# Two tiles each for the keys, the half-head queries and the context rows of a decoder layer, with rewritten orders for its first and last groups

## The chip, the cores and the metric

The kernel runs on one core of one Trainium2 chip. It is written against the engines themselves: TensorE (PE), VectorE (DVE), ScalarE (ACT), GpSimd (POOL) and SyncE (SP, whose queue issues the transfers). The metric is the device time of one execution in microseconds.

## The reference, cut to what matters

One pre-LayerNorm decoder layer in f32 on 64 sequences of 64 tokens with 128 features: causal self-attention with 16 heads of 64, cross-attention to a context of the same shape with 16 heads of 8, and a feed-forward layer of 16 routed experts (top 4 of 16, chosen within 2 of 4 groups) and one shared expert of inner size 96.

```
x = x + attn(layernorm(x))                    # q,k,v: 128 -> 16 x 64; softmax(q k / 8), causal; / 8; @ v; @ proj
x = x + xattn(layernorm(x), ctx, ctx)         # q from x, k and v from ctx; 16 heads of 8; @ Wo.T
h = layernorm(x)
combine = top4(sigmoid(h @ gate_w.T) + bias)  # weights of the chosen experts, normalised, x 2.5
hact = silu(h @ w1[e]) * (h @ w3[e]) * combine[:, e]
x = x + sum_e(hact[e] @ w2[e]) + shared(h)
```

## The kernel before

The 4096 tokens are cut into 16 groups of 256 (`GROUPS`). Each group passes through some 60 small steps, with these names: `a_*` is self-attention (`a_ln`, `a_norm`, `a_xT` the transposed rows, `a_qk` 0 to 7 the projections of queries and keys for two heads each, `a_v`, `a_s` scores and softmax, `a_t` transposed weights, `a_pv` the product with the values, `a_pr` the output projection), `b_*` is cross-attention (`b_ln` the load of the context rows, `b_xT` the transposes of normalised rows and context, `b_qk`, `b_kbd`, `b_v`, `b_s`, `b_t`, `b_pv`, `b_write` and `b_back` a round trip of the result through DRAM (`z_dram`) that rearranges it, `b_zt`, `b_o`), `c_*` is the feed-forward layer (`c_xT`, `c_lg`, `c_route`, `c_ct` the transposed expert weights, `c_cb` their broadcast through DRAM (`comb_dram`) into the tile CB, `c_gu` 0 to 12 the inner layer by blocks of 128 rows, `c_dn` 0 to 12 the outer, `c_out`). "name.n.g" is part n of step name for group g. A step has a part on each engine that takes part in it, and these meet at semaphores.

No scheduler runs: for every engine a table written by hand gives the order of its steps. `HEAD` holds the order for about the first five groups, `ORDERS` the order of one period of the steady part, in which steps of up to five groups stand mixed ("-k" is how many groups a step lags), `TAIL` the order from some steps of group 11 or 12 to the end. Each engine works strictly by its table, so that a step that waits holds all that stand behind it, on SyncE's queue too. `BANKS` assigns PSUM banks to the results.

What the change touches: the tiles `KT`, `QT` (keys and queries, transposed, for the 256 tokens of a group; 8 parts of 2 heads) and `cin` (context rows). ScalarE's `a_qk` (L842 and following) copies each part from PSUM into KT (L847) and QT (L848); part 0 of group g waits on `pe_as` until the scores of group g-1 (L627) are done. SyncE's `b_ln` (L505 to L508) loads group g's rows into cin once `pe_bxT` says that TensorE's b_xT of group g-1 has read the last. SyncE's `c_cb.0` waits for ScalarE's combT and writes it to comb_dram (L521); c_cb.1 to c_cb.4 wait until GpSimd is done with their part of CB and issue 6 transfers each (L532). `b_write` waits for VectorE's zc (L541), `b_back` for the write (L546). `w13_in` is a staging tile for expert weights in f32; VectorE makes `w_lo` from it (L1256) in the head, and it isn't read later. `NJ` is 8, `JU` 4, `NPAIR` 2, `TG` 256.

## Time and profile before

| | |
|---|---|
| median of 3 runs | 758.13 us (757.67 to 761.57) |
| the profiled execution | 757.59 us, span 755.4 us |
| mean granted clock of TensorE | 0.988 |
| busy: TensorE, its weight loads, VectorE, ScalarE, GpSimd | 95%, 87%, 80%, 59%, 40% |

The time counts all of an execution, the span only from the first to the last instruction. A busy share is an average over the head, where weights are loaded and only one group is under way, the steady part with five groups in it, and the tail, where the groups run out. Lines are those of the kernel before (L627 is its line 627).

### The profile page before, as it was taken

To read this page: it belongs to the slowest core of one execution; us is meant where nothing else is said; L and a number is where in the kernel's file an instruction comes from. 1 tells how busy PE (TensorE), PEld (TensorE's weight loads), DVE (VectorE), ACT (ScalarE), POOL (GpSimd) and SP (SyncE) were. 2 spreads that over 40 slices of the span, in tenths; PEclk is the share of its full clock that TensorE was granted. 3 is DMA by queue.
4 is the path that set the end of the run, shared out by engine and by line. 5 is a ranking of instruction groups with operands and counts; after the bars stand their busy time and mean duration, and the time that the engine had idled before them with its cause. 6 is when DMAs were issued, how large, how long until landed. Compare 5 with 4: busy or idle time off the path is not lost.

```text
span 755.4 us, 27397 instructions
## 1 busy us (share of the span) xinstructions
PE 715.8 (95%) x10980; PEld 657.4 (87%) x10980; DVE 604.0 (80%) x1738; ACT 442.9 (59%) x1078; POOL 299.9 (40%) x413
## 2 busy tenths in 40 slices
PE   5799999999999999999999999999999999988977
PEld 5577797989999998989999898998879999887877
DVE  3747698887887889798788979888868878868885
ACT  5467777567565665656567565756557464635322
POOL 1313404353533526253452626344162533524444
PEclk9899999999999999999999999999999999989999
DMA  9510201230231322123131212231131221222322
GB/s 199 162 29 3 37 14 47 70 96 17 40 91 23 87 40 60 54 48 83 23 97 30 70 45 54 76 65 31 40 83 37 56 83 10 64 61 64 84 84 71
DMA packets 124525, 45.88 MB, mean 61 GB/s; under 512 B 75248, under 2 KB 123504, under 8 KB 124272
## 3 DMA queue, kind: packets, MB, share of 16 engines
q1 hardware_dynamic: 124400, 44.14, 24.3%
q8 instruction: 87, 1.43, 0.8%
q14 instruction: 38, 0.31, 0.2%
HBM read 39.65 MB, written 4.46 MB: 58 GB/s over the span
## 4 chain that ended last, share of the span: by engine, by line
PE 69%; DVE 15%; issue 5%; POOL 4%; ACT 3%; DMA 1%; SPq 1%; POOLq 0%; DVEq 0%; ACTq 0%
PE PS L773 9%; PE PS L578 8%; PE PS L662 7%; PE PS L580 7%; PE PS L579 7%; PE PS L724 4%; PE PS L650 4%; PE PS L711 4%; PE PS L636 4%; POOL DA L1310 3%; DVE mxA L1029 2%; PE PS L627 2%; PE PS L702 2%; DVE HB L1182 2%; DVE HB L1184 2%
## 5 line engine op out<-in xcount | busy, mean ns | idle before, releaser
L1290 POOL TENSOR_TENSOR HB<-HB,CB 128x256 f32<-128x256 f32 x192 | 139.9, 732 | 239.1 <-DVE HB L1184 220.9
L950 ACT ACTIVATE HB<-PS 128x256 f32<-128x256 f32 (+1 forms) x208 | 79.0, 386 | 110.2 <-PE PS L773 71.9
L578 PE MATMUL PS<-x_hi,w_hi 128*128 128x256 f32 (+1 forms) x416 | 127.0, 305 | 0.1
L773 PE MATMUL PS<-w2s,HB 128*128 128x128 f32 (+1 forms) x832 | 121.0, 279 | 4.7 <-POOL HB L1290 4.3
L580 PE MATMUL PS<-x_lo,w_hi 128*128 128x256 f32 (+1 forms) x416 | 116.6, 280 | 0.0
L579 PE MATMUL PS<-x_hi,w_lo 128*128 128x256 f32 (+1 forms) x416 | 116.4, 280 | 0.0
L773 PEld LDWEIGHTS PS<-w2s,HB 128*128 128x128 f32 (+1 forms) x832 | 106.9, 191 | 10.2 <-POOL HB L1290 6.3
L1182 DVE SCALAR_TENSOR_TENSOR HB<-HB,PS 128x256 f32<-128x256 f32 (+1 forms) x208 | 85.4, 411 | 28.7 <-ACT HB L950 27.4
L1184 DVE SCALAR_TENSOR_TENSOR HB<-PS,HB 128x256 f32<-128x256 f32 (+1 forms) x208 | 88.2, 424 | 7.2
L1310 POOL TENSOR_TENSOR DA<-DA,rA 128x512 f32<-128x512 f32 x64 | 66.7, 1047 | 56.1 <-DVE rA L1052 55.0
L578 PEld LDWEIGHTS PS<-x_hi,w_hi 128*128 128x128 f32 (+1 forms) x416 | 78.1, 188 | 1.6 <-DVE DB L1033 0.4
L578 PE MATMUL PS<-xT_hi,wqk_hi 128*128 128x256 f32 x256 | 76.4, 299 | 3.0 <-DVE xT_lo L1023 1.7
L579 PEld LDWEIGHTS PS<-x_hi,w_lo 128*128 128x128 f32 (+1 forms) x416 | 78.3, 188 | 0.6
L580 PEld LDWEIGHTS PS<-x_lo,w_hi 128*128 128x128 f32 (+1 forms) x416 | 78.0, 187 | 0.0
L847 ACT ACTIVATE KT<-PS,bqk 128x256 f32<-128x256 f32 x128 | 63.0, 492 | 18.0 <-PE PS L580 17.4
L579 PE MATMUL PS<-xT_hi,wqk_lo 128*128 128x256 f32 x256 | 72.5, 283 | 0.0
L580 PE MATMUL PS<-xT_lo,wqk_hi 128*128 128x256 f32 x256 | 72.5, 283 | 0.0
L1271 POOL TENSOR_TENSOR rs<-ve,half 128x2 f32<-128x2 f32 x48 | 33.3, 695 | 93.5 <-DVE ve L1003 92.6
L848 ACT ACTIVATE QT<-PS,bqk 128x256 f32<-128x256 f32 x128 | 63.4, 495 | 0.0
L662 PE MATMUL PS<-wproj,zT 64*128 64x128 f32 x1024 | 61.5, 275 | 0.0
L662 PEld LDWEIGHTS PS<-wproj,zT 64*128 64x128 f32 x1024 | 58.4, 188 | 1.9 <-ACT zT L873 0.2
L578 PEld LDWEIGHTS PS<-xT_hi,wqk_hi 128*128 128x128 f32 x256 | 48.8, 191 | 4.4 <-issue 3.3
(136 smaller groups left out, 1614.3 us busy)
## 6 DMA issues: line engine op xcount, KB each, us to landing
CB<-comb_dram SPq DMA_DIRECT2D x128, 96.0 KB, 2.7
CB<-comb_dram SPq DMA_DIRECT2D x128, 64.0 KB, 2.6
CB<-comb_dram SPq DMA_DIRECT2D x128, 32.0 KB, 2.4
xin<-in_x SPq DMA_DIRECT2D x16, 128.0 KB, 2.4
cin<-in_ctx SPq DMA_DIRECT2D x16, 128.0 KB, 2.7
xres<-in_x_hba SPq DMA_DIRECT2D x32, 64.0 KB, 2.3
z_dram<-zc SPq DMA_DIRECT2D x32, 64.0 KB, 4.0
zr<-z_dram SPq DMA_DIRECT2D x32, 64.0 KB, 2.0
```

What stands on the lines that cost most here:

```text
L578: mm(o, w_hi, x_hi, start=True, stop=False)
L579: mm(o, w_lo, x_hi, start=False, stop=False)
L580: return mm(o, w_hi, x_lo, start=False, stop=True)
L662: last = mm(bank_of("a_pr", t)[:, 0:E], zT[d, r, :], wproj[d, r, :], start=(r == 0), stop=(r == NR - 1))
L773: last = mm(bank_of("c_dn", 0)[:, t * E:(t + 1) * E], HB[(NC * g + c) % 3][0:m, t * P:(t + 1) * P], w2s[0:m, c, :], start=(c == 0 and t == ...
L847: func(KT[:, j, :], b[:, TG:2 * TG], ACT.Identity, bias=bqk[:, 1, j:j + 1])
L848: func(QT[:, j, :], b[:, 0:TG], ACT.Identity, bias=bqk[:, 0, j:j + 1])\
L950: func(HB[(NC * g + c) % 3][0:m, :], bank_of("c_gu", c)[0:m, 0:TG], ACT.Tanh, scale=0.5)\
L1182: stt(hb, hb, 1.0, o[0:m, 0:TG], ALU.add, ALU.mult).then_inc(dve_p1, 1)
L1184: stt(hb, o[0:m, TG:2 * TG], 0.5, hb, ALU.mult, ALU.mult).then_inc(free("c_gu", c), 1)
L1290: nc.gpsimd.tensor_tensor(HB[(NC * g + c) % 3][:], HB[(NC * g + c) % 3][:], CB[:, c, :], ALU.mult)\
L1310: nc.gpsimd.tensor_tensor(D, D, rA[:, u, :].unsqueeze(2).to_broadcast([P, HU, SEQ]), ALU.mult)\
```

## The change

`KT` becomes two tiles, KT0 and KT1, by the parity of the group. `QT` is cut into halves of four parts: the first half has QT0 and QT1 in turns, the second QT2 for groups 0, 1 and all even ones, and for odd groups from 3 on the first 1024 columns of w13_in; `queries(x, g)` picks one. ScalarE's a_qk.0 therefore waits for the scores of group g-2, not g-1; a_qk.4 of groups 1 and 2, which share QT2 with the group before, still waits for the scores of g-1; a_qk.4 of group 3 waits for VectorE's use of w13_in. `cin` becomes cin0 and cin1 with a semaphore each, and `b_ln` of group g loads the rows of group g+1 (group 0 loads both). HEAD and TAIL are written anew for all five engines; ORDERS and BANKS are as they were. The code from HEAD's end on is shown whole, of the tables SyncE's two, TAIL's cut.

```diff
     "sync": """
-        a_ln.0.0 a_ln.0.1 b_ln.0.0 a_s.0.0 b_ln.0.1 a_s.0.1 a_ln.0.2 a_ln.0.3 b_write.0.0 b_write.1.0
...
+        b_ln.0.0 a_ln.0.0 a_ln.0.1 a_s.0.0 a_s.0.1 a_ln.0.2 a_ln.0.3 b_write.0.0 b_write.1.0 b_ln.0.1
+        b_ln.0.2 b_back.0.0 b_back.1.0 a_s.0.2 b_write.0.1 b_back.0.1 b_write.1.1 b_back.1.1 b_ln.0.3
...
     "sync": """
-        a_ln.0.12 a_ln.0.13 b_write.1.10 a_s.0.12 b_back.0.10 c_cb.0.9 b_ln.0.12 b_back.1.10 c_cb.1.9
-        a_ln.0.14 c_cb.2.9 b_write.0.11 a_s.0.13 c_out.0.8 c_cb.3.9 b_write.1.11 c_cb.4.9 b_back.0.11
-        b_ln.0.13 b_back.1.11 c_cb.0.10 c_cb.1.10 c_cb.2.10 c_out.0.9 c_cb.3.10 a_s.0.14 b_write.0.12
...
-        c_cb.1.15 c_cb.2.15 c_cb.3.15 c_cb.4.15 c_out.0.14 c_out.0.15""",
+        a_ln.0.12 b_ln.0.12 b_write.1.10 a_ln.0.13 a_s.0.12 b_back.0.10 b_back.1.10 c_cb.0.9 c_cb.1.9
+        a_ln.0.14 c_cb.2.9 c_cb.3.9 a_s.0.13 c_cb.4.9 c_cb.0.10 b_write.0.11 b_write.1.11 b_back.0.11
+        b_back.1.11 c_out.0.8 c_cb.1.10 c_cb.2.10 c_cb.3.10 c_out.0.9 b_write.0.12 b_write.1.12 c_cb.4.10
...
@@ -342,15 +341,19 @@
         xin, xres = [sb(f"xin{k}", [P, NPAIR, E]) for k in range(2)], sb("xres", [P, NPAIR, E])
         xh1, X1 = sb("xh1", [P, NPAIR, E]), [sb(f"X1_{k}", [P, NPAIR, E]) for k in range(2)]
         xT_hi, xT_lo = sb("xT_hi", [P, TG], F32R), sb("xT_lo", [P, TG], F32R)
-        QT = sb("QT", [P, NJ, TG])
-        KT = sb("KT", [P, NJ, TG])
+
+
+        QT = [[sb(f"QT{x}", [P, JU, TG])[:] for x in range(2)],
+              [sb("QT2", [P, JU, TG])[:],
+               w13_in[:].rearrange("p a n -> p (a n)")[:, 0:JU * TG].rearrange("p (j t) -> p j t", t=TG)]]
+        KT = [sb(f"KT{k}", [P, NJ, TG])[:] for k in range(2)]
         V = sb("V", [P, NPAIR, 2, NJ, DH])
         DA = [sb("DA0", [P, 512]), sb("DA1", [P, 512])]
         PTA, zT = [sb("PTA0", [P, 512]), sb("PTA1", [P, 512])], sb("zT", [P, NR, P])
         mxA = [sb("mxA0", [P, HU]), sb("mxA1", [P, HU])]
         smA, rA = sb("smA", [P, HU]), sb("rA", [P, NU, HU])
 
-        cin = sb("cin", [P, NPAIR, E])
+        cin = [sb(f"cin{k}", [P, NPAIR, E]) for k in range(2)]
         xh2, X1b = sb("xh2", [P, NPAIR, E]), sb("X1b", [P, NPAIR, E])
         X2 = [sb(f"X2_{k}", [P, NPAIR, E]) for k in range(3)]
         xcT = sb("xcT", [P, 2, TG])
@@ -388,7 +391,7 @@
 
         s_ident = sem("s_ident"); s_bqk = sem("s_bqk"); s_wv = sem("s_wv"); dve_wv = sem("dve_wv")
         s_wqk = [sem("s_wqk0"), sem("s_wqk1")]; s_w = sem("s_w"); s_mask = sem("s_mask"); s_wp = sem("s_wp"); s_w13 = sem("s_w13"); s_wrest = sem("s_wrest")
-        s_xin = [sem("s_xin0"), sem("s_xin1")]; s_xres = sem("s_xres"); s_ctx = sem("s_ctx"); s_out = sem("s_out")
+        s_xin = [sem("s_xin0"), sem("s_xin1")]; s_xres = sem("s_xres"); s_ctx = [sem("s_ctx0"), sem("s_ctx1")]; s_out = sem("s_out")
         act_w = sem("act_w"); dve_w = sem("dve_w"); pool_w = sem("pool_w")
         dve_mask = sem("dve_mask"); dve_bias = sem("dve_bias"); pool_bvp = sem("pool_bvp"); dve_wsum = sem("dve_wsum")
         act_w13 = sem("act_w13"); dve_w13 = sem("dve_w13")
@@ -431,6 +434,10 @@
         xr_g = x_hba.rearrange("(g j t c) e -> g t j c e", j=NPAIR * NJ, t=2, c=2 * NA)
         out_g = out.rearrange("(g j t c) e -> g t j c e", j=NPAIR * NJ, t=2, c=2 * NA)
 
+        def queries(x, g):
+
+            return QT[g % 2 if x == 0 or g > 1 else 0][x]
+
         def due(count):
 
             return count > 0
@@ -503,9 +510,13 @@
                     sp.dma_start(xin[(g + 1) % 2][:], x_g[g + 1]).then_inc(s_xin[(g + 1) % 2], 16)
 
             def b_ln(n, g):
-                if due(g):
-                    sp.wait_ge(pe_bxT, g)
-                sp.dma_start(cin[:], ctx_g[g]).then_inc(s_ctx, 16)
+
+                if g == 0:
+                    sp.dma_start(cin[0][:], ctx_g[0]).then_inc(s_ctx[0], 16)
+                if g + 1 < GROUPS:
+                    if due(g):
+                        sp.wait_ge(pe_bxT, g)
+                    sp.dma_start(cin[(g + 1) % 2][:], ctx_g[g + 1]).then_inc(s_ctx[(g + 1) % 2], 16)
 
             def a_s(u, g):
                 if u == 0:
@@ -625,7 +636,7 @@
                             for h2 in range(2):
                                 o, d = 64 * (h2 ^ x), slice(64 * h2, 64 * h2 + 64)
                                 last = mm(S[x][o:o + 64, jj * P + b2 * SEQ:jj * P + (b2 + 1) * SEQ],
-                                          QT[d, JU * x + jj, tok], KT[d, JU * x + jj, tok],
+                                          queries(x, g)[d, jj, tok], KT[g % 2][d, JU * x + jj, tok],
                                           start=False, stop=True, skip_group_check=True)
                 last.then_inc(pe_as, 1)
 
@@ -665,13 +676,13 @@
 
             def b_xT(n, g):
                 pe.wait_ge(ln_xh[1], g + 1)
-                pe.wait_ge(s_ctx, 16 * (g + 1))
+                pe.wait_ge(s_ctx[g % 2], 16 * (g // 2 + 1))
                 wait_banks(pe, g, [], [("b_xT", 0)])
                 o = bank_of("b_xT", 0)
                 for t in range(NPAIR):
                     tr(o[:, t * P:(t + 1) * P], xh2[:, t, :], ident[:])
                 for t in range(NPAIR):
-                    last = tr(o[:, TG + t * P:TG + (t + 1) * P], cin[:, t, :], ident[:])
+                    last = tr(o[:, TG + t * P:TG + (t + 1) * P], cin[g % 2][:, t, :], ident[:])
                 last.then_inc(pe_bxT, 1)
 
             def b_qk(n, g):
@@ -842,10 +853,14 @@
             def a_qk(j, g):
                 b = bank_of("a_qk", j)
                 act.wait_ge(pe_aqk, NJ * g + j + 1)
-                if j == 0 and due(g):
+                if j == 0 and due(g - 1):
+                    act.wait_ge(pe_as, NPAIR * (g - 1))
+                if j == JU and 0 < g < 3:
                     act.wait_ge(pe_as, NPAIR * g)
-                func(KT[:, j, :], b[:, TG:2 * TG], ACT.Identity, bias=bqk[:, 1, j:j + 1])
-                func(QT[:, j, :], b[:, 0:TG], ACT.Identity, bias=bqk[:, 0, j:j + 1])\
+                if j == JU and g == 3:
+                    act.wait_ge(dve_w13, 1)
+                func(KT[g % 2][:, j, :], b[:, TG:2 * TG], ACT.Identity, bias=bqk[:, 1, j:j + 1])
+                func(queries(j // JU, g)[:, j % JU], b[:, 0:TG], ACT.Identity, bias=bqk[:, 0, j:j + 1])\
                     .then_inc(free("a_qk", j), 1)
 
             def a_v(n, g):
```

SyncE near the end of group 10 (names: CB rows with c_cb, z_dram with b_write.0.11, xres with a_s.0.13, out with c_out.0.8). The kernel before, from the last transfers of c_cb.2.9 on:

```order
L532 DMA CB<-comb_dram 32x256
L532 DMA CB<-comb_dram 96x256
L541 DMA z_dram<-zc 128x16x8
L515 DMA xres<-in_x_hba 128x1x128 x2
L551 DMA out_0<-yo 16x8x128 x2
L532 DMA CB<-comb_dram 96x256
L532 DMA CB<-comb_dram 32x256
L532 DMA CB<-comb_dram 64x256 x2
L532 DMA CB<-comb_dram 32x256
L532 DMA CB<-comb_dram 96x256
```

The kernel after, from the last transfers of c_cb.2.9 on (the first of "96x256 x2" is its last, the second the first of c_cb.3.9):

```order
L543 DMA CB<-comb_dram 96x256 x2
L543 DMA CB<-comb_dram 32x256
L543 DMA CB<-comb_dram 64x256 x2
L543 DMA CB<-comb_dram 32x256
L543 DMA CB<-comb_dram 96x256
L526 DMA xres<-in_x_hba 128x1x128 x2
L543 DMA CB<-comb_dram 96x256
...
L532 DMA comb_dram<-combT 2x16x128
L552 DMA z_dram<-zc 128x16x8 x2
L557 DMA zr<-z_dram 128x128 x2
L562 DMA out_0<-yo 16x8x128 x2
```

The transfers of c_cb.3.9 moved ahead of z_dram, xres and the outputs; z_dram and zr of group 11 moved behind c_cb.4.9 and the comb_dram of group 10.

SyncE at the last load of context rows. Before, it is b_ln.0.15, behind the CB transfers of group 12:

```order
L532 DMA CB<-comb_dram 64x256 x2
L532 DMA CB<-comb_dram 32x256
L532 DMA CB<-comb_dram 96x256
L508 DMA cin<-in_ctx 128x2x128
L541 DMA z_dram<-zc 128x16x8 x2
L546 DMA zr<-z_dram 128x128 x2
```

After, it is in b_ln.0.14:

```order
L532 DMA comb_dram<-combT 2x16x128
L557 DMA zr<-z_dram 128x128
L519 DMA cin1<-in_ctx 128x2x128
L543 DMA CB<-comb_dram 96x256
L543 DMA CB<-comb_dram 32x256
L543 DMA CB<-comb_dram 64x256 x2
```

The load moved from behind the 24 CB transfers of group 12 to ahead of them.

TensorE in group 1 (L605 to L607 before and L616 to L618 after are a_v; L636 and L647 are a_t; L650 and L661 a_pv). Before:

```order
L619 MATMUL PS<-maskb,identb 64x512 x4
L627 MATMUL PS<-KT,QT 64x64 x32
L605 MATMUL PS<-wv_hi,xT_hi 128x512
L606 MATMUL PS<-wv_hi,xT_lo 128x512
L607 MATMUL PS<-wv_lo,xT_hi 128x512
L636 MATMUL PS<-ident,DA 128x128 x8
L605 MATMUL PS<-wv_hi,xT_hi 128x512
```

After:

```order
L630 MATMUL PS<-maskb,identb 64x512 x4
L638 MATMUL PS<-KT,QT 64x64 x32
L647 MATMUL PS<-ident,DA 128x128 x8
L616 MATMUL PS<-wv_hi,xT_hi 128x512
L617 MATMUL PS<-wv_hi,xT_lo 128x512
L618 MATMUL PS<-wv_lo,xT_hi 128x512
L616 MATMUL PS<-wv_hi,xT_hi 128x512
```

The eight transposes of a_t.0.1 and a_t.1.1 moved from between a_v.2.1 and a_v.3.1 to ahead of both.

## Rows read from the trace of the kernel before

**Rows 1.** The page: span, busy shares, one costly group, two kinds of transfer.
```profile
span 755.4 us, 27397 instructions
...
PE 715.8 (95%) x10980; PEld 657.4 (87%) x10980; DVE 604.0 (80%) x1738; ACT 442.9 (59%) x1078; POOL 299.9 (40%) x413
...
L847 ACT ACTIVATE KT<-PS,bqk 128x256 f32<-128x256 f32 x128 | 63.0, 492 | 18.0 <-PE PS L580 17.4
...
z_dram<-zc SPq DMA_DIRECT2D x32, 64.0 KB, 4.0
zr<-z_dram SPq DMA_DIRECT2D x32, 64.0 KB, 2.0
```

**Rows 2.** Windows: stretch, length, busy us of each engine, PEclk, DMA share, GB/s.
```profile
188.00:231.60 43.60, 43.18 (x693) 40.55 (x691) 36.48 (x109) 27.12 (x68) 18.72 (x26) 1.00 0.26 57
...
668.50:674.00 5.50, 4.92 (x71) 4.58 (x72) 0.59 (x3) 0.71 (x3) 0.88 (x2) 0.58 0.02 4
674.00:690.00 16.00, 15.31 (x137) 13.96 (x137) 13.40 (x38) 5.22 (x14) 8.72 (x13) 0.93 0.19 27
690.00:712.50 22.50, 20.47 (x218) 18.50 (x216) 20.19 (x61) 10.30 (x26) 9.28 (x13) 1.00 0.37 89
...
26.00:38.50 12.50, 9.39 (x155) 7.86 (x156) 8.59 (x17) 7.04 (x16) 2.76 (x3) 0.73 0.17 59
549.00:554.00 5.00, 4.83 (x80) 3.73 (x81) 1.41 (x3) 0.99 (x3) 4.64 (x7) 0.66 0.39 104
```

**Rows 3.** Waits of TensorE, 188.0 to 231.6: us, times, longest.
```profile
PE PS L636 <- POOL DA L1310: 0.4, 1, 0.4
```

**Rows 4.** Timeline of TensorE: start, us, what, [idle before].
```profile
187.78 2.05 PE L724 MATMUL PS<-Vc,PTB 128*64 128x18 f32 x64
...
190.00 1.10 PE L627 MATMUL PS<-KT,QT 64*64 64x64 f32 x64
...
549.17 0.71 PE L773 MATMUL PS<-w2s,HB 128*128 128x128 f32 x4 [2.33 <-POOL HB L1290]
...
551.43 1.92 PE L627 MATMUL PS<-KT,QT 64*64 64x64 f32 x64
...
669.08 0.42 PE L672 MATMUL PS<-ident,xh 128*128 128x128 f32 x2 [2.67 <-issue]
...
669.86 3.61 PE L724 MATMUL PS<-Vc,PTB 128*64 128x18 f32 x64
```

**Rows 5.** Timeline of VectorE (DVE) and ScalarE (ACT) at three places.
```profile
95.05 3.55 DVE L1256 TENSOR_TENSOR w_lo<-w_in,w_hi 128x3264 fp32r<-128x3264 f32 x1
...
106.36 0.52 ACT L847 ACTIVATE KT<-PS,bqk 128x256 f32<-128x256 f32 x1
...
673.51 0.36 DVE L1081 RECIPROCAL rB<-PS 128x32 f32<-128x32 f32 x1 [4.88 <-PE PS L724]
```

**Rows 6.** Chain of waits near 540 (start, us, what), and ScalarE's combT there.
```profile
537.59 0.43 DVE zc L1086
...
538.04 0.38 SPq L541
...
542.51 0.58 SPq L532
...
548.40 0.73 POOL HB L1290
...
546.38 0.24 ACT L943 COPY combT<-PS 32x128 f32<-32x128 f32 x1
```

**Rows 7.** Timeline of SyncE's queue in the tail.
```profile
652.10 14.26 SPq L532 DMA_DIRECT2D CB<-comb_dram  x24
666.41 0.43 SPq L508 DMA_DIRECT2D cin<-in_ctx  x1
```

**Rows 8.** Timeline of TensorE in the head and near the end.
```profile
57.10 0.65 PE L636 MATMUL PS<-ident,DA 128*128 128x128 f32 x4 [0.22 <-POOL DA L1310]
...
728.38 0.33 PE L756 MATMUL PS<-ident,wsel_w 128*128 128x128 f32 x1 [2.18 <-DVE wsel_w L1174]
```

## What the change will do to the time: the prediction

> **What bounds the kernel now.** I read the page's busy shares first: TensorE 95%, the next engine, VectorE, 80% [rows 1]. So the question for any edit is which of TensorE's idle stretches it closes. The windows say where those are. In the steady part a window of 43.60 us, the period of one group of tokens, holds 43.18 us of TensorE work [rows 2], and its waits are a single idle of 0.4 us, released by GpSimd's normalisation DA (L1310) [rows 3]. Nothing there can give more than 0.4 us a period. The rest of the idle time is at the two ends. In the last 220 us two waits stand out: 2.33 us at 549.17 (c_dn.6.9, released by GpSimd's HB) and 2.67 us at 669.08 (b_xT.0.15, "issue") [rows 4]. Behind each the granted clock is at half, 1.2 of 2.4 GHz: the 64 score products of L627 take 1.92 us where they take 1.10 in the steady part, and the 64 of L724 take 3.61 where they take 2.05 [rows 4]. The chain of waits says what stands behind the first, SyncE's queue what stands behind the second. The profiled execution took 757.59 us (span 755.4); the median of the runs is 758.13, 0.54 above. I sum against 757.59; the 0.54 is small against the range.
>
> **The doubled tiles by themselves: 0.** Before, ScalarE's a_qk.0.g writes the only KT and QT after group g-1's scores (L627). If that wait ever ended last, L847 would be idle on L627. It is idle 18.0 us, 17.4 of them on L580, the projection it copies [rows 1]: the wait removed costs nothing in this order. The new wait (a_qk.4.3 stands until VectorE has made w_lo from w13_in, whose space the second half of QT borrows in odd groups) is met too: w_lo is done at 95.05 + 3.55 = 98.6, a_qk.4.3 runs at 106.36, 7.8 us later [rows 5]. The two cin tiles remove nothing in the steady part either: its table is unchanged and no wait on cin is listed there [rows 3]. What second tiles do is permit other tables; HEAD and TAIL are rewritten for all five engines, and the sum is about these.
>
> **First place, near 540 us (c_cb.3.9).** The chain reads [rows 6]: VectorE's zc at 537.59, SyncE's z_dram at 538.04, then two xres and two outputs, and only at 542.51 the CB rows of c_cb.3.9; GpSimd's HB runs at 548.40 and c_dn.6.9 starts at 549.17 after its 2.33. In the changed order c_cb.3.9 stands straight behind c_cb.2.9 and ahead of z_dram, xres and the outputs. Even if it were issued no sooner than z_dram was, it would be 542.51 - 538.04 = 4.5 us earlier, more than 2.33; it should be far earlier, as it no longer stands for zc. So the wait goes. What is next late? The z_dram of group 11 now stands behind c_cb.0.10, which must wait for ScalarE's combT (c_ct.0.10), copied at 546.38 [rows 6] and some 2.5 earlier once the wait is gone. Near 544, then, z_dram 4.0 us to land and zr 2.0 [rows 1] with issues between them: zr is there near 551.3. b_zt.0.11 comes some 3 us of TensorE work after the old c_dn.6.9, near 552.4 by my estimate. That cover is thin, 1 us. I take -2.33. The half clock behind it: the window 549 to 554 has a mean clock of 0.66, 5.0 x 0.34 = 1.7 us lost [rows 2]. I expect it to go with the idle ahead of it: together -4.0, bounds -2.3 (the clock falls all the same) and 0 (zr takes its place in full).
>
> **Second place, 652 to 690 us (b_ln.0.15).** SyncE issues the 24 CB transfers of group 12 in one row, 14.26 us from 652.10, and cin only behind them, at 666.41 [rows 7]; b_xT.0.15 has been idle for 2.67 when it starts at 669.08. In the new order ctx[15] is issued by b_ln.0.14 ahead of these transfers. Its tile cin1 is free once b_xT.0.13 has run, over a period (43.6 us) before. So the 2.67 goes. The half clock: the windows 668.5 to 674 at 0.58 and 674 to 690 at 0.93, 5.5 x 0.42 + 16 x 0.07 = 3.4 us lost [rows 2], of which L724 shows 3.61 - 2.05 = 1.56 [rows 4]. TensorE would gain 6.1. But from 674 on VectorE is busy 13.40 of 16 and 20.19 of 22.5 us [rows 2], and c_ct.0.15, which starts the last chain, waits 2.18 for VectorE's wsel_w [rows 8]. VectorE's own gain is what it idles on L724, 4.88 before 673.51 [rows 5]. So bounds -4.9 (VectorE alone counts) and -6.1 (TensorE's whole loss); I take -5.5, the middle, as the two take turns at being late there. After c_ct.0.15 come comb_dram, the CB transfers and the outputs in nearly the old order, so a shift of c_ct.0.15 is a shift of the end.
>
> **Head.** (a) ScalarE copies a_v.1.0 ahead of one exponential of group 0. TensorE's next transposes hang on GpSimd and VectorE, which it does not move: 0. (b) In group 1 TensorE takes a_t.0.1 and a_t.1.1 ahead of a_v.2.1. At 57.10 the second of them had idled 0.22 with a_v.2.1 in front of both [rows 8], three matrix products at some 0.3 us each net; without that cover it waits 0.7 to 0.9 more, and a_v.2.1 behind it then fills nothing. (c) In groups 2 to 4 steps are swapped in the same manner: 0 to +0.4. (d) The queue: x[2] now stands behind the two large weight transfers and a second context tile ahead of them; group 2 begins a period later for TensorE, so 0, and what VectorE may stand for it is in the bound. Together +0.9, bounds 0 (waits further on absorb it) and +1.5.
>
> **Rest of TAIL.** The steps are the same in number; swaps among c_gu, c_dn and a_qk change no work. In groups 12, 14 and 15 I find three pairs where a step moves ahead of its cover by some 0.1 us each. One c_gu now stands before c_ct.0.15, inside the 2.18 that it waits anyway: 0. Together +0.3, bounds 0 and +0.6.
>
> **Sum:** 757.6 - 4.0 - 5.5 + 0.9 + 0.3 = 749.3, the forecast. The terms' bounds give 757.6 - 4.0 - 6.1 = 747.5 and 757.6 - 4.9 + 1.5 + 0.6 = 754.8. In the head the clock is at half too (26 to 38.5 us at 0.73, 12.5 x 0.27 = 3.4 lost [rows 2]); if the new order lifts one of its two stretches, 1.7 more goes: 747.6 from the forecast, 745.8 from the lower bound.
>
> **Rivals.** (1) *The first wait is only replaced.* c_cb.0.10 ahead of z_dram makes zr late by more than the thin cover; TensorE idles 2.3 us at b_zt.0.11 and the clock falls again: 749.3 + 4.0 = 753.3. For it: the cover is 1 us. Against: it must be missed by 3.3. (2) *The tail is bound by VectorE.* In the steady window VectorE is busy 36.48 of 43.60 [rows 2], and each a_s or b_pv that is swapped behind a c_gu comes 0.4 to 0.8 us later for ScalarE and TensorE. A dozen such places, at 0.6 each, over the last five groups eat 7.5: 757. Against: 16% of VectorE's time is free. (3) *Slower: SyncE's queue is held.* In the new TAIL b_ln.0.12 stands second and waits for b_xT.0.11, which moved behind c_dn.6.8; behind it queue z_dram and zr of group 10 and all CB rows of group 9. My estimate leaves 3.5 us of cover for zr and 6 for CB. Each us of hold beyond it is one on TensorE, and an idle as long as those in [rows 4] has been followed by a half clock, 1.7 and 3.4 us. It decides when the queue is held about 9 us beyond its cover: 749.3 + 9 + 3.4 = 761.7. Against: b_xT.0.11 waits only for xh2 and cin, both early. (4) *The doubled tiles feed the steady part.* If the idle of 0.4 in each period were a wait for a free KT or cin, seven periods would lose it: 749.3 - 7 x 0.4 = 746.5. Its releaser is GpSimd's DA [rows 3] and the copy into KT waits for L580 [rows 1], so this has little chance. The Trainium skill, "Perfetto Trace Analysis", section "Optimization Strategy", says that a gap which repeats on the engine that should be saturated can mean too little space for the next tile; by that rule the second tiles would close it, which the releaser in this trace speaks against.
>
> **Numbers.** Forecast case (749.3, between 747.5 and 752) 0.62; with a lifted clock in the head, or case 4 (near 746.5 to 747.6), 0.08; case 1 (753.3) 0.15; case 2 (757) 0.10; case 3 (761.7) 0.05. The range 745.8 to 756.0 leaves out case 3 and most of case 2. What a measurement of this kernel can tell from no change is 0.5%, 3.8 us: faster is below 754.3, slower above 761.9. Faster: 0.62 + 0.08 + 0.12 of case 1 = 0.82; same: the rest of case 1, case 2 and a bit of case 3, 0.14; slower 0.04.
>
> **What the changed profile would show.** Steady windows of 43.6 us with 43.2 of TensorE and the same 0.4 on DA: the doubled tiles are worth 0. No wait above 1 us at c_dn.6.9 and a granted clock of 1.0 in that place; a wait at b_zt.0.11, released by zr, is case 1. No wait at b_xT.0.15, the 64 of L724 in group 14 at 2.05 us, VectorE's idle of 4.88 gone, c_ct.0.15 some 8 us earlier. In the head an idle of 0.7 to 1.1 at a_t.1.1 where it was 0.22. Wrong would be: a new idle of over 2 us with a half clock behind it, SyncE standing still for more than 3 us near 500, or a c_ct.0.15 that moved much less than TensorE at 670.

## The result, and the profile after

| | before | after |
|---|---|---|
| median | 758.1 us (5 runs, 757.67 to 761.57) | 750.66 us (5 runs, 749.12 to 751.13) |
| profiled execution, span | 757.59, 755.4 | 750.66, 748.4 |
| mean granted clock | 0.988 | 0.994 |

The ratio is 0.9906, 95% interval 0.9879 to 0.9934: 0.9% less, with the whole interval below 1. The forecast was 749.3, range 745.8 to 756.0.

The page of the changed kernel (span, busy shares, ScalarE's copy into KT, two kinds of transfer), to be read against [rows 1]:

```profile
span 748.4 us, 27399 instructions
...
PE 711.1 (95%) x10980; PEld 654.9 (88%) x10980; DVE 605.5 (81%) x1738; ACT 442.6 (59%) x1078; POOL 300.3 (40%) x413
...
L862 ACT ACTIVATE KT<-PS,bqk 128x256 f32<-128x256 f32 x128 | 63.9, 499 | 13.7 <-PE PS L591 13.4
...
z_dram<-zc SPq DMA_DIRECT2D x32, 64.0 KB, 4.1
zr<-z_dram SPq DMA_DIRECT2D x32, 64.0 KB, 1.9
```

TensorE's busy time fell by 4.7 us with the same 10980 instructions: that is work done at the full clock which was done at half of it before. The other 2.3 of the 7.0 us of span are idle time. The copy into KT (L862, the old L847) is still idle on the projection: 13.4 of its 13.7 us.

Windows of the changed kernel (stretch, length, busy us of PE, PEld, DVE, ACT, POOL, then clock, DMA share, GB/s), to be read against [rows 2]:

```profile
189.60:233.20 43.60, 43.18 (x693) 40.54 (x691) 36.50 (x109) 27.13 (x68) 18.73 (x26) 1.00 0.24 57
540.00:560.00 20.00, 19.84 (x288) 17.62 (x288) 16.82 (x39) 11.18 (x29) 15.09 (x21) 1.00 0.27 57
660.00:680.00 20.00, 19.00 (x225) 17.34 (x224) 18.41 (x55) 7.61 (x23) 10.20 (x15) 1.00 0.15 22
...
26.00:38.50 12.50, 7.64 (x148) 6.34 (x149) 9.01 (x17) 6.06 (x12) 2.76 (x3) 0.77 0.12 39
```

and the waits of TensorE from 189.6 to 233.2 (us, times, longest), which answer to [rows 3]:

```profile
PE PS L647 <- POOL DA L1325: 0.4, 1, 0.4
```

The steady part is the same to the hundredth, with its one idle of 0.4 on GpSimd's DA. In the tail the clock is 1.00 in both places where it had fallen; in the head it still falls.

TensorE's timeline of the changed kernel at the places of [rows 4] and [rows 8] (start, us, what, [idle before <- releaser]; L784 is the old L773, L683 the old L672, L735 the old L724, L647 the old L636, L767 the old L756, L743 reads zr):

```profile
57.45 0.66 PE L647 MATMUL PS<-ident,DA 128*128 128x128 f32 x4 [0.53 <-POOL DA L1325]
58.48 0.66 PE L647 MATMUL PS<-ident,DA 128*128 128x128 f32 x4 [0.37 <-POOL DA L1325]
...
548.81 0.61 PE L784 MATMUL PS<-w2s,HB 128*128 128x128 f32 x4
...
552.43 0.27 PE L743 MATMUL PS<-ident,zr 128*128 128x128 f32 x1
...
662.72 0.38 PE L683 MATMUL PS<-ident,xh 128*128 128x128 f32 x2
...
665.29 2.05 PE L735 MATMUL PS<-Vc,PTB 128*64 128x18 f32 x64
...
690.13 0.41 PE L722 MATMUL PS<-ident,DB 128*128 128x128 f32 x2 [1.50 <-DVE x_lo L1125]
...
720.90 0.33 PE L767 MATMUL PS<-ident,wsel_w 128*128 128x128 f32 x1 [1.18 <-DVE wsel_w L1189]
```

No idle ahead of c_dn.6.9 (548.81, was 2.33), none ahead of b_xT.0.15 (662.72, was 2.67), and L735 of group 14 takes 2.05 where L724 took 3.61. The last two rows are b_t.3.15 and c_ct.0.15, each with a wait for VectorE. SyncE's queue shows why the two long waits are gone:

```profile
519.37 7.25 SPq L543 DMA_DIRECT2D CB<-comb_dram  x12
528.19 1.22 SPq L526 DMA_DIRECT2D xres<-in_x_hba  x2
...
544.78 0.66 SPq L532 DMA_DIRECT2D comb_dram<-combT  x1
545.54 1.33 SPq L552 DMA_DIRECT2D z_dram<-zc  x2
549.25 1.67 SPq L557 DMA_DIRECT2D zr<-z_dram  x2
...
642.23 0.44 SPq L519 DMA_DIRECT2D cin<-in_ctx  x1
642.72 14.47 SPq L543 DMA_DIRECT2D CB<-comb_dram  x24
```

The 12 transfers from 519.37 are c_cb.2.9 and c_cb.3.9 together: the latter are out by 526.6, where they stood until 542.51 before [rows 6]. The last context rows are issued at 642.23, 24 us earlier than the 666.41 of [rows 7], ahead of the 24 transfers.

**Where the 7 us went.** I took TensorE's start of the same step in both traces; the table has how much later (+) or earlier (-) the changed kernel crosses each stretch than the kernel before.

| stretch, from step to step | after |
|---|---|
| start to a_s.0.0 | +0.45 |
| a_s.0.0 to a_s.0.1 (end of group 0) | +0.93 |
| a_s.0.1 to a_qk.0.2 (group 1) | +0.93 |
| a_qk.0.2 to a_qk.0.4 (groups 2, 3) | -0.77 |
| a_qk.0.4 to c_ct.0.10 (steady part and first of TAIL) | -0.02 |
| c_ct.0.10 to a_pr.0.15 (first place) | -3.65 |
| a_pr.0.15 to c_ct.0.15 (second place) | -5.35 |
| c_ct.0.15 to c_dn.12.15 (the end) | +0.54 |
| sum | -6.94 |

Each such table compares one execution of one kernel with one execution of the kernel before, and the clock does not fall at the same places in every execution.

### The profile page after: what moved, and what is told of

Read it like the earlier page. It is cut to its first block, busy times and chain, and to the rows that moved or that the text cites. A ratio compares the mean times of both kernels' runs of the same rounds, so it can differ in the third digit from the quotient of the medians.

```text
span 748.4 us, 27399 instructions
## 1 busy us (share of the span) xinstructions
PE 711.1 (95%) x10980; PEld 654.9 (88%) x10980; DVE 605.5 (81%) x1738; ACT 442.6 (59%) x1078; POOL 300.3 (40%) x413
## 4 chain that ended last, share of the span: by engine, by line
PE 71%; DVE 15%; issue 5%; POOL 4%; ACT 3%; DMA 1%; SPq 1%; POOLq 0%; DVEq 0%; ACTq 0%
PE PS L784 9%; PE PS L589 8%; PE PS L673 8%; PE PS L591 8%; PE PS L590 8%; PE PS L661 5%; PE PS L735 4%; PE PS L647 4%; PE PS L722 4%; POOL DA L1325 3%; DVE mxA L1044 2%; PE PS L713 2%; PE PS L638 2%; DVE HB L1197 2%; DVE HB L1199 2%
## 5 line engine op out<-in xcount | busy, mean ns | idle before, releaser
L784 PE MATMUL PS<-w2s,HB 128*128 128x128 f32 (+1 forms) x832 | 121.8, 279 | 3.0 <-POOL HB L1305 2.5
L784 PEld LDWEIGHTS PS<-w2s,HB 128*128 128x128 f32 (+1 forms) x832 | 107.3, 191 | 9.3 <-POOL HB L1305 6.0
L862 ACT ACTIVATE KT<-PS,bqk 128x256 f32<-128x256 f32 x128 | 63.9, 499 | 13.7 <-PE PS L591 13.4
L881 ACT COPY PTA<-PS 128x512 f32<-128x512 f32 x64 | 36.5, 587 | 26.3 <-PE PS L647 26.1
```

Of the source, the lines that this page charges most:

```text
L784: last = mm(bank_of("c_dn", 0)[:, t * E:(t + 1) * E], HB[(NC * g + c) % 3][0:m, t * P:(t + 1) * P], w2s[0:m, c, :], start=(c == 0 and t == ...
L862: func(KT[g % 2][:, j, :], b[:, TG:2 * TG], ACT.Identity, bias=bqk[:, 1, j:j + 1])
```

## The experiments

The theory on trial (A): the two places on SyncE's queue are the gain, each a wait and a half clock behind it; the second tiles have no part in it, and the new HEAD costs 1 us. The rivals were that the clock falls there anyway, that the second tiles are needed, that the gain is handed on to other waits. Each ratio is to runs of the kernel before on the same chip. The kernel before spreads from 753.2 to 762.4 us over 54 executions on three chips, with medians of 758.3, 756.9 and 757.4. Much of that spread goes with the clock: the executions' mean granted clock goes from 0.979 (760.2 to 762.1 us) to 0.993 (755.1 us), and the one profiled has 0.988.

### One move for the first place: e1_cb_ahead

```diff
-        a_ln.0.14 c_cb.2.9 b_write.0.11 a_s.0.13 c_out.0.8 c_cb.3.9 b_write.1.11 c_cb.4.9 b_back.0.11
+        a_ln.0.14 c_cb.2.9 c_cb.3.9 b_write.0.11 a_s.0.13 c_out.0.8 b_write.1.11 c_cb.4.9 b_back.0.11
```

> The kernel before, with one step moved in SyncE's TAIL: c_cb.3.9 stands straight behind c_cb.2.9, ahead of b_write.0.11. Single tiles, every other table as before. Theory A (the wait of 2.33 us at c_dn.6.9 is SyncE's order, and the half clock behind it comes from that wait): the wait is gone, L627 of group 13 takes 1.10 us where it took 1.92, the time is 4.0 us less, ratio 0.9947. Rival B (the clock falls there anyway): 2.3 us less, 0.997, with L627 still at 1.9. Rival C (the wait reappears at b_zt.0.11 or at a later CB): within 1 us of the kernel before.

Measured: 756.66 us, ratio 0.9975 (0.9948 to 1.0001). None of the three. TensorE's timeline shows the first place as theory A has it, and the second one worse than before:

```profile
548.35 1.10 PE L627 MATMUL PS<-KT,QT 64*64 64x64 f32 x64
...
666.18 0.66 PE L672 MATMUL PS<-ident,xh 128*128 128x128 f32 x2 [3.57 <-issue]
...
667.20 3.61 PE L724 MATMUL PS<-Vc,PTB 128*64 128x18 f32 x64
```

and SyncE's queue:

```profile
648.30 15.17 SPq L532 DMA_DIRECT2D CB<-comb_dram  x24
663.51 0.43 SPq L508 DMA_DIRECT2D cin<-in_ctx  x1
```

From c_ct.0.10 to a_pr.0.15 TensorE is 4.00 us quicker. From there to c_ct.0.15 it is 2.74 slower, and 1.25 more to the end: all given back in this execution, the slowest of e1's twelve (758.5 us, clock 0.981). The queue starts its 24 transfers 3.8 us earlier (648.30 for 652.10) but takes 15.17 us for them where it took 14.26, so that TensorE, 3.8 us earlier too, waits 3.57 instead of 2.67. And the half clock lasts longer behind it. In e1's windows (the same columns; the last is around c_ct.0.15, which waited 2.15 us)

```profile
664.00:680.00 16.00, 13.82 (x124) 13.37 (x125) 7.59 (x22) 3.09 (x9) 4.93 (x8) 0.68 0.20 34
680.00:700.00 20.00, 18.00 (x204) 16.05 (x202) 17.46 (x55) 9.55 (x24) 8.44 (x13) 0.91 0.29 76
724.00:734.00 10.00, 7.81 (x52) 7.24 (x50) 7.63 (x21) 2.17 (x6) 3.66 (x5) 0.83 0.16 50
```

the clock is 0.68, 0.91 and 0.83. The kernel before has 0.79, 1.00 and 1.00, the last behind a wait of 2.18 us:

```profile
664.00:680.00 16.00, 13.34 (x133) 12.69 (x132) 9.90 (x30) 3.85 (x11) 3.89 (x6) 0.79 0.27 53
680.00:700.00 20.00, 17.76 (x193) 15.40 (x191) 17.57 (x54) 10.43 (x26) 9.11 (x14) 1.00 0.24 69
...
724.00:734.00 10.00, 7.75 (x63) 7.15 (x62) 8.65 (x24) 2.62 (x8) 3.69 (x6) 1.00 0.18 47
```

That is 16 x 0.11 + 20 x 0.09 = 3.6 us up to 700 and 10 x 0.17 = 1.7 behind c_ct.0.15.

That the move brought this on isn't shown. e4 below has SyncE's table as before, and in its profile the same stretches are 2.84 and 1.31 us slower, with a wait of 3.54 and a clock of 0.68, 0.91 and 0.83 in the same windows. The medians say that part of the gain is kept: 756.66 against 758.31 in the kernel before on this chip, by the interval 0 to 3.9 us. Multiplying each execution's span by its mean clock gives an estimate of the span at full clock: its median is 741.8 us for e1 and 744.6 for the kernel before. So some 2.8 us, about the wait of 2.33, are gone, and what is lost again is clock (a median of 0.9835 where the kernel before has 0.986). The two e1 executions with a clock of 0.993 took 751.53 and 751.99 us, less than any of the 54 of the kernel before.

### One move for the second place: e2_ctx_ahead, and the same with less room: f3_ctx_before_last

```diff
-        c_cb.1.12 c_cb.2.12 c_cb.3.12 c_cb.4.12 b_ln.0.15 b_write.0.14 b_write.1.14 b_back.0.14 b_back.1.14
+        b_ln.0.15 c_cb.1.12 c_cb.2.12 c_cb.3.12 c_cb.4.12 b_write.0.14 b_write.1.14 b_back.0.14 b_back.1.14
```

> The kernel before, with b_ln.0.15 moved in SyncE's TAIL ahead of c_cb.1.12, that is ahead of the 24 transfers of CB. Only one cin tile. Theory A (the single tile has been free since b_xT.0.14 at 626, so the order alone held the load): b_xT.0.15 waits for nothing, L724 of group 14 takes 2.05 us, the time falls by 5.0 to 5.5 us, ratio 0.993. Rival B (the second tile is needed, the load comes too late in the one tile all the same): less than 1 us of gain. Rival C (VectorE is behind in that stretch, so that TensorE's 6.1 us are mostly handed on as waits): 2 to 3 us, with new waits on VectorE behind 690.

f3 puts it between c_cb.3.12 and c_cb.4.12:

```diff
-        c_cb.1.12 c_cb.2.12 c_cb.3.12 c_cb.4.12 b_ln.0.15 b_write.0.14 b_write.1.14 b_back.0.14 b_back.1.14
+        c_cb.1.12 c_cb.2.12 c_cb.3.12 b_ln.0.15 c_cb.4.12 b_write.0.14 b_write.1.14 b_back.0.14 b_back.1.14
```

> The kernel before with b_ln.0.15 only one step earlier, between c_cb.3.12 and c_cb.4.12: 18 of the 24 transfers stay ahead of it. Theory A (only the moment of landing counts, 2.67 us late before): cin is issued near 662.6, 3.8 us earlier, lands at 665.3, ahead of the 666.4 at which TensorE gets to b_xT.0.15; no wait, no half clock, 5.0 to 5.5 us less, ratio 0.993, the same as with all 24 behind it. Rival B (the transfers in flight delay its landing, or a short wait brings the half clock as well): 3 us or less.

Measured: e2 752.74 us, ratio 0.9921 (0.9896 to 0.9947); f3 752.53, 0.9933 (0.9908 to 0.9958). From a_pr.0.15 to c_ct.0.15 TensorE is 5.56 and 5.08 us quicker, with one cin tile: theory A for e2, and for f3 at this place. The queue and TensorE of f3:

```profile
652.74 10.58 SPq L532 DMA_DIRECT2D CB<-comb_dram  x18
663.37 0.43 SPq L508 DMA_DIRECT2D cin<-in_ctx  x1
663.84 4.25 SPq L532 DMA_DIRECT2D CB<-comb_dram  x6
```

```profile
666.90 0.38 PE L672 MATMUL PS<-ident,xh 128*128 128x128 f32 x2
667.43 2.05 PE L724 MATMUL PS<-Vc,PTB 128*64 128x18 f32 x64
```

The rows land 3.3 us after 663.37, at 666.7, 0.2 before TensorE wants them, and there is neither a wait nor a half clock here. Issued 3.0 us sooner (663.37 for 666.41), the load costs nothing at this place.

f3's execution has two half clocks further on, which e2's hasn't. The second stands behind c_ct.0.15, which waits 2.16 us in f3 and 2.18 in e2. f3, then e2:

```profile
680.00:700.00 20.00, 18.28 (x217) 16.71 (x206) 18.27 (x56) 9.22 (x23) 6.24 (x9) 0.91 0.35 84
720.00:730.00 10.00, 7.84 (x54) 7.56 (x53) 7.66 (x21) 2.18 (x6) 3.08 (x5) 0.83 0.16 46
```

```profile
724.00:734.00 10.00, 9.84 (x80) 9.41 (x81) 7.70 (x21) 2.94 (x8) 4.90 (x7) 1.00 0.25 69
```

From c_ct.0.15 to the end f3 is 1.25 us slower than the kernel before, e2 0.06. The first place stays in e2: its wait and its clock,

```profile
550.38 0.71 PE L773 MATMUL PS<-w2s,HB 128*128 128x128 f32 x4 [1.81 <-POOL HB L1290]
...
551.96 1.89 PE L627 MATMUL PS<-KT,QT 64*64 64x64 f32 x64
```

### Both moves, single tiles: e3_both_ahead

> Both moves at once, single tiles, HEAD as before. Theory A (the two places add up and nothing of the second tiles is needed): 9.0 to 9.5 us less than before, near 748.6, ratio 0.988, which would be 2 us faster than the changed kernel, as its new head costs 1.6. Rival B (the second tiles and the rewritten tail carry part of the gain): 751 or above.

Its diff is that of e1 and of e2 together. Measured: 749.41 us, ratio 0.9881 (0.9850 to 0.9912). TensorE gains 4.01 in the first stretch and 5.24 in the second:

```profile
550.15 1.10 PE L627 MATMUL PS<-KT,QT 64*64 64x64 f32 x64
...
664.78 2.05 PE L724 MATMUL PS<-Vc,PTB 128*64 128x18 f32 x64
```

Two moved words in SyncE's table give what the whole change gives (0.9881 and 0.9906, with intervals that overlap): theory A. With the second place mended first (e2, 752.74), the first is worth 3.3 us of median, near its 4.0. That e3 beats the change by 2 us, as I had expected, isn't shown.

### The tiles by themselves: e4_keys_only and e5_ctx_only

e4 doubles KT and QT alone, e5 cin alone, each with the code of the change and all tables as before:

```diff
...
-                if j == 0 and due(g):
-                    act.wait_ge(pe_as, NPAIR * g)
-                func(KT[:, j, :], b[:, TG:2 * TG], ACT.Identity, bias=bqk[:, 1, j:j + 1])
+                if j == 0 and due(g - 1):
+                    act.wait_ge(pe_as, NPAIR * (g - 1))
...
+                func(KT[g % 2][:, j, :], b[:, TG:2 * TG], ACT.Identity, bias=bqk[:, 1, j:j + 1])
...
```

> The kernel before with only KT and QT doubled and ScalarE's waits changed as in the change; cin single, all tables as before. Theory A (the wait on the scores never ended last): no difference, ratio 0.999 to 1.001, steady windows of 43.60 with 43.18 us of TensorE. Rival B (the wait held ScalarE in front of a_qk.0 now and then and the 0.4 us of idle per period comes of it): 7 x 0.4 = 2.9 us less, ratio 0.996.

```diff
...
-                if due(g):
-                    sp.wait_ge(pe_bxT, g)
-                sp.dma_start(cin[:], ctx_g[g]).then_inc(s_ctx, 16)
+                if g == 0:
+                    sp.dma_start(cin[0][:], ctx_g[0]).then_inc(s_ctx[0], 16)
+                if g + 1 < GROUPS:
+                    if due(g):
+                        sp.wait_ge(pe_bxT, g)
+                    sp.dma_start(cin[(g + 1) % 2][:], ctx_g[g + 1]).then_inc(s_ctx[(g + 1) % 2], 16)
...
```

> The kernel before with only cin doubled and b_ln loading one group ahead; KT and QT single, all tables as before. b_ln.0.14 of the old table stands ahead of c_cb.0.11 and now loads the rows of group 15. Theory A (doubling cin is one way to get the load ahead of the CB transfers, nothing else): 5.0 to 5.5 us less, ratio 0.993, as with the moved step alone; the wait of 2.33 at 549 stays. Rival B (two loads at the start delay the first weights, each 128 KB): part of it is lost in the head, 1 us.

Measured: e4 759.39 us, 1.0004 (0.9978 to 1.0029); e5 750.44 us, 0.9900 (0.9860 to 0.9940). The keys and queries are worth nothing, and e4's steady window is that of the kernel before:

```profile
188.00:231.60 43.60, 43.18 (x692) 40.55 (x691) 36.45 (x109) 27.09 (x69) 18.71 (x25) 1.00 0.23 57
```

e5 gains 5.53 us in the second stretch, since loading a group ahead takes the last rows past the 24 transfers, as e2's move does. So two cin tiles, with every table as before, are by themselves worth as much as e2's move (0.9900 and 0.9921, intervals that overlap): they are one way to mend the second place, the moved step is another. Theory A's "the second tiles have no part in it" holds for the keys and queries; of cin the runs show that the second tile isn't needed, not that it does nothing. The 1 us of rival B isn't there (a_s.0.0 comes 1.04 us earlier). e5 shows 2.03 us more in the first stretch, with the wait still there:

```profile
546.87 0.71 PE L776 MATMUL PS<-w2s,HB 128*128 128x128 f32 x4 [1.81 <-POOL HB L1293]
...
548.44 1.10 PE L630 MATMUL PS<-KT,QT 64*64 64x64 f32 x64
```

The wait is 1.81, as in e2, but the clock didn't fall: L630 takes 1.10 where e2's L627 takes 1.89. In e4 the wait is 2.00 and the clock stays up as well. So a wait of about 2 us brings a half clock in some executions and not in others; the longer ones at the second place (2.67, 3.57, and 3.54 in e4) brought it each time that they were there. The wait of c_ct.0.15 is of the same kind: 2.15 to 2.18 us in all kernels with the old TAIL, with a half clock behind it in e1, e4 and f3 and none in the others. Nothing that I changed explains the difference in the first place between e2 and e5; it stays open.

### The tables: e6_after_one_kt and e7_after_old_head

e6 is the changed kernel with single KT and QT (the inverse of e4's diff), e7 the changed kernel with the five HEAD tables of before.

```diff
...
-        KT = [sb(f"KT{k}", [P, NJ, TG])[:] for k in range(2)]
+        QT = sb("QT", [P, NJ, TG])
+        KT = sb("KT", [P, NJ, TG])
...
-                if j == 0 and due(g - 1):
-                    act.wait_ge(pe_as, NPAIR * (g - 1))
+                if j == 0 and due(g):
+                    act.wait_ge(pe_as, NPAIR * g)
...
```

> The changed kernel with one KT and one QT again and ScalarE's old wait on the scores of the group before; cin double, all tables as after. Theory A (the new tables don't use the freedom that the second tiles give): 750.7, the same as the changed kernel within 0.5. Rival B (the new tables run a_qk.0 ahead of the last scores of the group before somewhere): ScalarE waits there on L638, TensorE behind it, 1 us or more slower than the changed kernel.

```diff
-        b_ln.0.0 a_ln.0.0 a_ln.0.1 a_s.0.0 a_s.0.1 a_ln.0.2 a_ln.0.3 b_write.0.0 b_write.1.0 b_ln.0.1
+        a_ln.0.0 a_ln.0.1 b_ln.0.0 a_s.0.0 b_ln.0.1 a_s.0.1 a_ln.0.2 a_ln.0.3 b_write.0.0 b_write.1.0
...
```

> The changed kernel with the HEAD tables of before for all five engines; tiles and TAIL as after. Theory A (the new HEAD costs 1.2 to 1.6 us: TensorE stood 1.62 later at the start of group 5, of which 0.45 was there before the first step that moved): 749.2 to 749.5. Rival B (the delay of the head is absorbed by waits in the steady part or is a chance of the first transfers): 750.7, no difference.

Measured: e6 751.14 us, 0.9904 (0.9868 to 0.9939); e7 750.04 us, 0.9892 (0.9857 to 0.9927). e6 is the changed kernel's time: even the new tables don't use the second tiles of keys and queries. In e6's profile the copy into KT is idle on the projection, 13.3 of 13.6 us:

```profile
L850 ACT ACTIVATE KT<-PS,bqk 128x256 f32<-128x256 f32 x128 | 63.8, 498 | 13.6 <-PE PS L583 13.3
```

e7's medians can't tell 0.6 us. The traces can, by stretches:

| stretch | after | e6, new HEAD | e7, old HEAD | e3, old HEAD |
|---|---|---|---|---|
| start to a_s.0.0 | +0.45 | 0.00 | +1.28 | +0.83 |
| a_s.0.0 to a_s.0.1 | +0.93 | +1.17 | +0.02 | +1.02 |
| a_s.0.1 to a_qk.0.2 | +0.93 | +0.94 | +0.01 | -0.02 |
| a_qk.0.2 to a_qk.0.4 | -0.77 | -0.76 | +0.06 | +0.03 |

The third and fourth rows belong to the tables: the new HEAD loses 0.93 in group 1 and gains 0.77 in groups 2 and 3. The first two rows move by 1 us among executions with the same table. So the new HEAD costs 0.2 us where its tables alone speak, and up to 1 more in group 0 that I can't ascribe.

### A stall that the change leaves alone: e8_late_sum, f2_late_sum_swap, f1_both_late_sum, f4_old_head_late_sum

The changed kernel's longest idle past the start is in group 0 (TensorE's timeline):

```profile
32.29 0.66 PE L647 MATMUL PS<-ident,DA 128*128 128x128 f32 x4 [2.74 <-POOL DA L1325]
```

Its chain of waits goes back over DA to a sum over the projection weights on VectorE:

```profile
26.58 3.70 DVE wsum_p L1226
30.28 0.60 DVE smA L1064
...
31.19 2.08 POOL DA L1325 x2
```

TensorE needs that sum only for L823, at 43.4. e8 moves it behind the sums of the softmax:

```diff
+                if step == "a_norm" and g == 2:
+                    weights_proj()
                 if step in does:
                     does[step](n, g)
...
-            first_time = {("a_xT", 0): lambda: weights_qk(0), ("a_t", 2): weights_proj, ("a_pr", 0): biases,
+            first_time = {("a_xT", 0): lambda: weights_qk(0), ("a_pr", 0): biases,
```

> The changed kernel with VectorE's sum over the projection weights (L1226, 3.70 us) moved from ahead of a_t.2.0 to ahead of a_norm.0.2, so that it no longer stands between the last scores of group 0 and their sums. Theory A (the wait of 2.74 us at a_t.2.0 and the half clock at 33 to 40 are both from it): 2.7 to 4.4 us less than the changed kernel, 746.3 to 748.0. Rival B (the sum is wanted for L823 at 43.4 and only moves the wait there): no gain.

Measured: 746.32 us, 0.9851 (0.9814 to 0.9888). a_s.0.0 to a_s.0.1 takes 2.57 us less than before and 3.50 less than in the changed kernel: the time is within theory A. The idle before the transposes is gone, and the sum, later by 9 us, is waited for by nobody:

```profile
31.30 1.91 PE L647 MATMUL PS<-ident,DA 128*128 128x128 f32 x8
```

```profile
35.44 3.87 DVE L1228 TENSOR_REDUCE wsum_p<-wproj 64x128 f32<-64x2048 f32 x1
```

Theory A's other half, that the half clock in the head is from this wait, fails in this profile: the wait is gone and the clock falls in the head all the same, 0.73 in the window that has 0.77 in the changed kernel.

```profile
26.00:38.50 12.50, 10.46 (x170) 9.09 (x170) 8.16 (x16) 8.84 (x20) 2.78 (x3) 0.73 0.19 66
```

The mean clock of e8's six executions goes from 0.992, the profiled one, to 1.000, so that it isn't there in all of them.

f2 adds to it the old order of group 1:

```diff
-        a_v.1.1 b_qk.0.0 a_s.1.1 a_t.0.1 a_t.1.1 a_v.2.1 a_v.3.1 a_pv.0.1 b_s.0.0 a_t.2.1 a_t.3.1 b_t.0.0
+        a_v.1.1 b_qk.0.0 a_s.1.1 a_v.2.1 a_t.0.1 a_t.1.1 a_v.3.1 a_pv.0.1 b_s.0.0 a_t.2.1 a_t.3.1 b_t.0.0
...
-        a_v.0.1 b_xT.0.0 a_s.0.1 a_s.1.1 b_qk.0.0 a_v.1.1 a_t.0.1 a_t.1.1 a_s.2.1 a_s.3.1 a_v.2.1 a_zt.0.1
+        a_v.0.1 b_xT.0.0 a_s.0.1 a_s.1.1 b_qk.0.0 a_v.1.1 a_t.0.1 a_v.2.1 a_t.1.1 a_s.2.1 a_s.3.1 a_zt.0.1
```

> The changed kernel with the late sum, and with a_v.2.1 back ahead of a_t.0.1 on TensorE and ahead of a_t.1.1 on ScalarE. Theory A (the lost cover is what the new HEAD costs): between a_s.0.1 and a_qk.0.2 TensorE takes 21.9 us as before, not 22.8; 0.9 us less than the run with the late sum alone, near 745.4 against 746.3. Rival B (the delay is from ScalarE's b_s.0.0 ahead of a_t.2.1 or the transposes of group 1, which stay as they are): the stretch stays at 22.8.

Measured: 746.64 us, 0.9837 (0.9801 to 0.9873). The stretch a_s.0.1 to a_qk.0.2 is 0.37 us longer than before, 0.94 in e8: the swap explains 0.57 of the 0.9, the rest is in the steps that stayed moved. Between theory and rival, and not visible in the median.

f1 is the kernel before with the diffs of e1, e2 and e8, f4 the changed kernel with those of e7 and e8; both have in VectorE's hooks

```diff
+                if step == "a_norm" and g == 2:
+                    weights_proj()
```

> The kernel before with single tiles and three moves: SyncE's c_cb.3.9 and b_ln.0.15 ahead, as in the run with both, and VectorE's sum L1211 (3.70 us) from ahead of a_t.2.0 to ahead of a_norm.0.2. Theory A (the three places add up, and none needs a second tile): the 9.0 of the two moves and 3.5 of the sum, 12.5 less, near 745.8, ratio 0.9835. Rival B (the sum's gain in the changed kernel came with its HEAD, where VectorE's a_ln.0.2 stands later): 748 or above.

> The changed kernel with the old HEAD tables and the late sum: the TAIL as after, the tiles doubled. Theory A (HEAD, sum and TAIL add up): 750.0 of the run with the old HEAD, less 3.5: 746.5; with the 0.9 of the lost cover saved against the run with the new HEAD and the late sum (746.3), as low as 745.4. Rival B (the rewritten TAIL is worth more than the two moves): over 1 us faster than the kernel before with the three moves, measured beside it.

f1 (the kernel before, single tiles, three moves): 747.67 us, 0.9859 (0.9824 to 0.9894). f4 (the changed kernel, old HEAD, late sum): 747.06 us, 0.9856 (0.9821 to 0.9890). f1's trace adds up as expected: 2.15 us less to a_s.0.1, 4.01 in the first place and 5.61 in the second; its median is 9.7 below its kernel before, not 12.5. By the ratio's interval it is 8.0 to 13.3 less, so the 12.5 isn't refuted; in the profiled execution a_s.0.0 came 2.11 us later (1.60 in f4's), which takes part of it. f4's median is 0.6 us below f1's: the rewritten TAIL is worth nothing that can be measured beyond two moves. f1 has one tile of each and the old tables but for three steps, and is as fast as any within the intervals; e8 and f2 have the lowest times, 0.6 and 0.5% below the changed kernel's median.

## Why the prediction was right, and where it was not

By the steps of the prediction, forecast against measured (the stretches of the first table):

- **The doubled tiles by themselves, 0.** Right for KT and QT, and shown by e4 and e6: 1.0004, and no change of the changed kernel. That the wait on the scores never ended last was readable in one row, L847's idle time. Wrong for cin: with two cin tiles and every table as before, e5 takes 0.9900 of the time, some 6.5 us less. I had looked at the steady part only. `b_ln` now loads a group ahead, and in the old TAIL too that carries the last rows past the 24 transfers. The sum didn't suffer, as it counts this gain once, under the second place. Nor are the second tiles what permits it: one tile and a moved step do the same (e2, e3).
- **First place, -4.0 (bounds -2.3 and 0).** -3.65 in the changed kernel, -4.00, -4.01 and -4.01 in e1, e3, f1, which have the old order of all other steps there. The others with the new TAIL have -2.26 (e8) to -3.66 (f4). The split into 2.33 of wait and 1.7 of half clock held in e1, e3 and f1. I had taken the half clock as certain with the wait; e4 and e5 show the wait without it. The next to be late, b_zt.0.11, I put at 552.4 with zr there near 551.3. TensorE ran it at 552.43 and did not wait; zr was issued from 549.25, with 1.9 us to land. The thin cover held.
- **Second place, -5.5 (bounds -4.9 and -6.1).** -5.35; -5.56, -5.24, -5.53 and -5.08 in e2, e3, e5, f3. That part of TensorE's gain would be handed on I had argued from VectorE's busy windows, and in the changed kernel b_t.3.15 waits 1.50 for VectorE's x_lo, new, while c_ct.0.15 waits 1.18 for wsel_w where it was 2.18.
- **Head, +0.9 (bounds 0 and +1.5).** +1.54 by a_qk.0.4, so just outside the bounds. The step of group 1 was right in size: 0.7 to 0.9 forecast, 0.93 measured; at 57.45 and 58.48 TensorE idles 0.53 and 0.37 for the two transposes together, where it was 0.22. Two steps were not: for groups 2 to 4 I had "0 to +0.4", and they gain 0.77; and I had nothing for the start and 0 for group 0, each of which moves by over 1 us with the same table. That was a missing term in the range, not in the sum.
- **Rest of TAIL, +0.3.** -0.02 to c_ct.0.10. Behind c_ct.0.15, where I had 0, +0.54, and +0.60 to +0.87 in the others with the new TAIL, against -0.14 to +0.12 in e2, e3, e5 and f1 with the old one. e1, e4 and f3 have the old one too and +1.25 to +1.31, but with the half clock behind c_ct.0.15. Where the clock stays up, the rewritten end costs 0.6 us, which I had missed.
- **Rivals.** (1) didn't happen, with about 1 us to spare. (2) didn't. Of (3) the first part did: SyncE's queue was held near 500, for 3.3 us (501.25 to b_ln.0.12's load at 504.54, behind b_xT.0.11), which I had named as a sign of being wrong; group 10's zr was issued from 507.90 for a need at 512.58, and it cost nothing: the cover, 3.5 us by my estimate, took it. (4) didn't, by the steady window.

The errors are small and all of one sign: +0.35 and +0.15 in the two places, +0.64 in the head, +0.22 in the rest, 1.36 in all, which is the 750.66 against the 749.3. The sum held because each saving was bounded by a wait that the trace listed and a clock that a window listed, and because the next event behind it was placed in time before it was counted. That it fits to 1.4 us is in part luck. The sum took its half clocks from one execution with a mean clock of 0.988, and the kernel before has 0.979 to 0.993 and 753.2 to 762.4 us; from another execution the same working would have priced them otherwise.

What I had not seen is how the two places hang together. I had added them up. With the second mended the first is worth 3.3 us of median (e2 to e3), alone 1.7 (e1); whether the rest is handed on to the second place or is the clock of these executions, the runs leave open.

## What to carry to other kernels

- When a transfer is late, look first at what stands ahead of it in the issuing engine's queue, and when its destination came free. Here c_cb.3.9 could be out 16 us before it was begun, cin was free from 627.1 on (the end of b_xT.0.14) and filled at 666.41, and two steps moved in one table gave what new tiles and ten rewritten tables did.
- Time saved ahead of a second stall may show in the median only in part until that stall is mended too (1.7 us alone, 3.3 behind the other repair). Make such repairs together before judging one of them.
- One profile is one execution. Compare its mean clock with those of the other executions before a half clock in it is put down to an edit.
- An idle engine's price is the wait plus what the clock costs behind it. Read both, and give the second its own chance.

## What the runs showed of the hardware that I had not expected

- The granted clock fell to half behind a wait of 1.81 us in e2 (L627 at 1.89 us for 64 products) and didn't behind one of 1.81 in e5 and 2.00 in e4 (1.10). Behind 2.33 in the kernel before it did, behind c_ct.0.15's 2.15 to 2.18 it did in three kernels and not in five. What decides between them isn't shown by these runs.
- 24 transfers from one queue took 13.6 to 15.2 us to issue in twelve kernels, 0.6 us each, and whatever stood behind them waited that long. The Trainium skill, "DMA: Bandwidth & Descriptors", section "Anatomy of one DMA — SWDGE (gpsimd) path", says that any wait on a semaphore happens on the issuing sequencer and never in the DMA engines. The queue's rows agree: before, a z_dram that waited for VectorE's zc of 537.59 held all behind it until 538.04, and then four more issues stood ahead of c_cb.3.9 until 542.51 [rows 6], while the changed kernel's queue had the same transfers out by 526.6.
- The start of the kernel varies by 2.2 us among executions: a_s.0.0 comes from 0.09 us earlier (e4) to 2.11 later (f1) than in the kernel before, all with the same order of the first transfers. That is more than the rewritten HEAD moved.
